# Last layer, dispatch: the normalization of the probabilities on VectorE, and the second bias added as PSUM is emptied

## What was changed

The 128x1024 product with the reciprocal moves from GpSimd to VectorE, directly behind the reciprocal and ahead of the next row maximum; GpSimd has no work left in the stage. The second bias is loaded to all 128 partitions, the products of ones with it go away, and VectorE adds it while it copies the output from PSUM. The load of the next group's weights also waits until the outputs are copied.

```diff
--- before.py
+++ after.py
@@ -2173,8 +2173,7 @@
     with ExitStack() as ctx:
         mem = Memory(nc, ctx, "soft")
         w1, w2 = mem.sb("w1", [P, DK, EG, SHID]), mem.sb("w2", [SHID, EG, D])
-        b1, b2 = mem.sb("b1", [SHID, EG]), mem.sb("b2", [1, EG, D])
-        ones = mem.sb("ones", [1, P])
+        b1, b2 = mem.sb("b1", [SHID, EG]), mem.sb("b2", [P, EG, D])
         mu_g = [mem.sb(f"mu_g{i}", [P, DK, BANK], F32R) for i in range(2)]
         probs = [mem.sb(f"probs{i}", [P, S]) for i in range(2)]
         weights = [mem.sb(f"weights{b}", [P, QT, BANK]) for b in range(B)]
@@ -2184,10 +2183,10 @@
         score = [mem.ps(f"score{i}", [P, S]) for i in range(2)]
         tbank = [mem.ps(f"tbank{i}", [P, BANK]) for i in range(2)]
         bank = [mem.ps(f"bank{i}", [P, BANK]) for i in range(2)]
-        names = ("weights_in ones_set mu_ready score_done max_done exp_done rinv_done probs_done half_done item_done "
-                 "in_copied gelu_done out_copied").split()
-        (weights_in, ones_set, mu_ready, score_done, max_done, exp_done, rinv_done, probs_done, half_done, item_done,
-         in_copied, gelu_done, out_copied) = (mem.sem(n) for n in names)
+        names = ("weights_in mu_ready score_done max_done exp_done rinv_done probs_done half_done item_done "
+                 "in_copied gelu_done out_copied absorbed_sp").split()
+        (weights_in, mu_ready, score_done, max_done, exp_done, rinv_done, probs_done, half_done, item_done,
+         in_copied, gelu_done, out_copied, absorbed_sp) = (mem.sem(n) for n in names)
         half_copied = [mem.sem(f"half_copied{i}") for i in range(2)]
 
         def run(eng, group):
@@ -2200,19 +2199,22 @@
             def _(sp):
                 def load(g):
                     for dst, src, pattern in ((w1[:, :, :, :], w1_d, "a p k e n -> (a p) k e n"), (w2[:, :, :], w2_d, "a p e n -> (a p) e n"),
-                                              (b1[:, :], b1_d, "a p e -> (a p) e"), (b2[:, :, :], b2_d, "a p e n -> (a p) e n")):
+                                              (b1[:, :], b1_d, "a p e -> (a p) e")):
                         index = (bass.ds(g, 1),) + (slice(None),) * (len(src.shape) - 1)
                         sp.dma_start(dst, src[index].rearrange(pattern)).then_inc(weights_in, 16)
+                    sp.dma_start(b2[:, :, :].rearrange("p e n -> p (e n)"),
+                                 b2_d[bass.ds(g, 1), 0, :, :].rearrange("a e n -> (a e n)").partition_broadcast(P)).then_inc(weights_in, 16)
 
                 load(0)
                 with sp.Fori(1, NEG) as g:
                     sp.wait_ge(item_done, g * NI)
+                    sp.sem_inc(absorbed_sp, 1)
+                    sp.wait_ge(out_copied, g * (B * 2))
+                    sp.sem_inc(absorbed_sp, 1)
                     load(g)
 
             @block.tensor
             def _(pe):
-                pe.wait_ge(ones_set, 1)
-
                 def group(it):
                     def scores(u):
                         b, e = divmod(u, EG)
@@ -2266,10 +2268,8 @@
                             pe.wait_ge(gelu_done, it * (B * EG) + b * EG + 2 * c + 2)
                             for j in range(2):
                                 e = 2 * c + j
-                                nc.tensor.matmul(bank[n % 2][:, j * D:(j + 1) * D], ones[0:1, :], b2[0:1, e, :],
-                                                 start=True, stop=False)
                                 last = nc.tensor.matmul(bank[n % 2][:, j * D:(j + 1) * D], hidden[:, e * SS:(e + 1) * SS],
-                                                        w2[:, e, :], start=False, stop=True)
+                                                        w2[:, e, :], start=True, stop=True)
                         last.then_inc(item_done, 1)
 
                     pe.wait_ge(mu_ready, it * 2 + 2)
@@ -2300,8 +2300,6 @@
             @block.vector
             def _(dve):
                 v = nc.vector
-                v.memset(ones[:, :], 1.0).then_inc(ones_set, 1)
-
                 def copy_mu(it):
                     for at_place, part in zip(mu_g, mu_n):
                         v.tensor_scalar(at_place[:, :, :], part[:, :, bass.ds(it * BANK, BANK)], 1.0, None, ALU.mult)\
@@ -2315,13 +2313,16 @@
                     def invert(u):
                         dve.wait_ge(exp_done, it * NU + u + 1)
                         v.reciprocal(rinv[:, u % 4:u % 4 + 1], rsum[:, u % 4:u % 4 + 1]).then_inc(rinv_done, 1)
+                        dve.wait_ge(rinv_done, it * NU + u + 1)
+                        v.tensor_scalar(probs[u % 2][:, :], probs[u % 2][:, :], rinv[:, u % 4:u % 4 + 1], None,
+                                        ALU.mult).then_inc(probs_done, 1)
 
                     def copy_out(x):
                         kind, b, c = x
                         dve.wait_ge(item_done, it * NI + at[x] + 1)
                         dst = results[:, b, bass.ds(it * EG + 2 * c, 2), :]
-                        v.tensor_scalar(dst, bank[at[x] % 2][:, :].rearrange("p (e d) -> p e d", e=2), 1.0, None,
-                                        ALU.mult).then_inc(out_copied, 1)
+                        v.tensor_tensor(dst, bank[at[x] % 2][:, :].rearrange("p (e d) -> p e d", e=2), b2[:, 2 * c:2 * c + 2, :],
+                                        ALU.add).then_inc(out_copied, 1)
 
                     wait(dve, score_done, it * NU)
                     copy_mu(it)
@@ -2374,16 +2375,6 @@
                         finish(x)
 
                 run(act, group)
-
-            @block.gpsimd
-            def _(pool):
-                def group(it):
-                    for u in range(NU):
-                        pool.wait_ge(rinv_done, it * NU + u + 1)
-                        nc.gpsimd.tensor_tensor(probs[u % 2][:, :], probs[u % 2][:, :],
-                                                rinv[:, u % 4:u % 4 + 1].broadcast_to([P, S]), ALU.mult).then_inc(probs_done, 1)
-
-                run(pool, group)
 
 
 def soft_combine_stage(nc, x_sb, xT, mu_n, results, ident):
```

## What the kernel has to compute

```python
logits = jnp.einsum('bnd,des->bnes', x_n, mu_n)
dispatch = jax.nn.softmax(logits, axis=1)
combine = jax.nn.softmax(logits.reshape(B, N, E * S), axis=-1)
slot_in = jnp.einsum('bnd,bnes->besd', x_ln, dispatch)
h = jax.nn.gelu(jnp.einsum('besd,edh->besh', slot_in, W1) + b1[None, :, None, :], approximate=False)
slot_out = jnp.einsum('besh,ehd->besd', h, W2) + b2[None, :, None, :]
out = jnp.einsum('bsd,bns->bnd', slot_out.reshape(B, E * S, D), combine)
```

## Where the time went without the edit

| what | before |
|---|---|
| median of 3 runs | 3579.52 us (3578.13 to 3589.37) |
| profiled execution: time, span | 3578.34 us, 3576.5 us |
| granted TensorE clock, mean of the span | 0.917 |
| PE busy | 2952.2 us (83%) |
| DVE busy | 2157.2 us (60%) |
| ACT busy | 1590.6 us (44%) |
| POOL busy | 1436.8 us (40%) |
| 2950 to 3320 us alone: PE, DVE, ACT, POOL busy | 318.93, 78.94, 92.89, 60.58 us |
| 2950 to 3320 us alone: granted clock | 0.88 |

### Profiler output for the unedited kernel

The page is one execution under the profiler, slowest core; times in us unless marked ns, Lnnn a source line. Parts: engine busy times, 40 slices in busy tenths (PEclk is TensorE's granted clock), DMA queues, the critical chain, the costliest instruction groups (busy, mean ns, idle before and its releaser), DMA issues. The chain is left out here.

```text
span 3576.5 us, 50214 instructions
## 1 busy us (share of the span) xinstructions
PE 2952.2 (83%) x16336; PEld 2312.9 (65%) x16336; DVE 2157.2 (60%) x3738; ACT 1590.6 (44%) x3214; POOL 1436.8 (40%) x1294
## 2 busy tenths in 40 slices
PE   5899998999998279923599999999999828888898
PEld 4666676676676279922477777777777615555787
DVE  5655655556655257635488888888888582222232
ACT  2434444434433034402367777777777512222221
POOL 2644655555544300030166666666666521111000
PEclk9999999999999589956699999999999958888999
DMA  1000000000000232221133333233232200000000
GB/s 72 1 1 1 16 1 2 15 1 1 7 1 1 107 127 98 88 79 41 59 106 107 96 106 114 86 113 111 92 107 95 92 33 1 6 6 6 0 0 24
DMA packets 122608, 180.64 MB, mean 51 GB/s; under 512 B 11108, under 2 KB 95076, under 8 KB 119528
## 3 DMA queue, kind: packets, MB, share of 16 engines
q1 hardware_dynamic: 119272, 168.99, 14.3%
q0 software_dynamic: 3072, 8.39, 0.7%
HBM read 155.33 MB, written 22.02 MB: 50 GB/s over the span
## 5 line engine op out<-in xcount | busy, mean ns | idle before, releaser
L653 POOL TENSOR_TENSOR attn_probs<-attn_probs,attn_rinv 128x1024 f32<-128x1024 f32 (+6 forms) x256 | 355.7, 1396 | 345.4 <-DVE attn_rinv L503 336.2
L581 ACT ACTIVATE attn_probs<-attn_score,attn_nmax 128x1024 f32<-128x1024 f32 (+6 forms) x256 | 213.5, 834 | 241.9 <-DVE attn_nmax L498 239.7
L388 PE MATMUL attn_bank<-attn_pT,attn_V 128*128 128x512 f32 (+3 forms) x832 | 318.7, 535 | 0.9 <-ACT attn_pT L458 0.9
L645 POOL TENSOR_TENSOR attn_rs<-attn_raw,attn_rope 64x512 f32<-64x512 f32 x160 | 238.7, 1492 | 196.8 <-ACT attn_raw L558 190.5
L407 PE MATMUL attn_score<-attn_kT,attn_qT 128*128 128x512 f32 (+3 forms) x1248 | 308.5, 377 | 6.5 <-ACT attn_probs L581 6.5
L1723 ACT ACTIVATE ssm_decay<-ssm_decay,ssm_tab 128x128 f32<-128x128 f32 x1024 | 312.5, 393 | 0.0
L1782 DVE SCALAR_TENSOR_TENSOR ssm_cv<-ssm_xbank,mamba_conv,ssm_cv 128x1021 f32<-128x1021 f32 (+2 forms) x192 | 245.5, 1279 | 92.3 <-ACT ssm_cv L1698 92.0
L417 PE MATMUL attn_tbank<-main_ident,attn_probs 128*128 128x128 f32 x1376 | 202.7, 280 | 76.5 <-DVE attn_pT L456 58.8
L388 PEld LDWEIGHTS attn_bank<-attn_pT,attn_V 128*128 128x128 f32 x832 | 160.1, 197 | 151.2 <-issue 131.0
L1640 PE MATMUL ssm_ybank<-ssm_wout,ssm_yg 128*128 128x256 f32 x1024 | 245.9, 384 | 3.9 <-issue 3.9
L407 PEld LDWEIGHTS attn_score<-attn_kT,attn_qT 128*128 128x128 f32 x1248 | 217.4, 191 | 42.0 <-issue 6.1
(11 more groups left out here) (271 smaller groups left out, 6449.3 us busy)
## 6 DMA issues: line engine op xcount, KB each, us to landing
ssm_decay<-sums_rows SPq DMA_DIRECT2D x128, 512.0 KB, 3.7
ssm_eacb<-decay_rows SPq DMA_DIRECT2D x224, 128.0 KB, 3.1
ffn_w_in<-moe_w_dram SPq DMA_DIRECT2D x16, 1024.0 KB, 6.1
moe_in<-disp_zeros SPq DMA_DIRECT2D x4, 1280.0 KB, 8.5
ffn_rows<-moe_in SPq DMA_DIRECT2D x8, 640.0 KB, 7.2
moe_out<-ffn_result SPq DMA_DIRECT2D x8, 640.0 KB, 6.5
ssm_wx_in<-ssm_wx_dram SPq DMA_DIRECT2D x8, 512.0 KB, 5.4
ssm_wg_in<-ssm_wg_dram SPq DMA_DIRECT2D x8, 512.0 KB, 4.7
```

Of the source, the lines that this page charges most:

```text
L388: last = nc.tensor.matmul(out[:, q0:], V[b][:, j, :], pT[c][:, j, q0:], start=(j == 0), stop=(j == nb - 1))
L581: nc.scalar.activation(probs[u % NP][:, 0:keys_of(i)], score[u % 2][:, 0:keys_of(i)], ACT.Exp, bias=nmax[:, u % NP:u % NP + 1], scale=1.0, ...
L645: nc.gpsimd.tensor_tensor(rs[i][lo:lo + DH // 2, :], raw[i][half, :], rope[half, table, c * BANK:(c + 1) * BANK], ALU.mult).then_inc(sin_d ...
L653: nc.gpsimd.tensor_tensor(row, row, rinv[:, u % NP:u % NP + 1].broadcast_to([P, keys_of(i)]), ALU.mult)\
```

## Measured

The kernel now needs 1.5% less time.

The kernel took 3527.44 us (median of 4 runs, 3526.37 to 3530.15) beside 3578.82 us for the kernel before: ratio 0.9851, 95% interval 0.9832 to 0.9871, or 51 us less. The profiled execution took 3527.75 us with a span of 3526.0 us. The whole difference lies in the dispatch. From its first score product to the first of the stage behind it the profiled execution before took 373.0 us (2947.5 to 3320.5 us of the span), the one after 320.3 us (2949.1 to 3269.4 us), 52.7 us less; the stretches ahead and behind are 1.6 us and 0.6 us longer.

What follows compares the result with a forecast made beforehand. The prediction took TensorE to bound the dispatch, held at its waits by the chain from scores to normalization. It summed 3579.5 - 22 (bias products) - 20 (shorter waits) = 3537 us, range 3520 to 3556 us.

Steps and rivals of the forecast that it cites:

- the products with the row of ones are 25.1 us busy, neighbours overlap a little, so I count 22 us: Dispatch, TensorE: 32 bias products in 64 matmul records, 25.1 us busy together; removing them saves 22 us.
- The normalization on VectorE takes 0.7 us, and a link, each wait for it, shortens by 1.3 us; 20 us for four groups: Dispatch, TensorE's waits: first and last of a group shorten by 1.3 us each, two middle ones vanish; 5.0 us per group.
- the saving isn't lost in a wait: Dispatch, outputs followed by VectorE copies: a shorter output also brings forward the copies and the next reciprocal or group's mu.
- VectorE has room, and the broadcast load hides: Dispatch: VectorE, busy 79 of 370 us, gets some 22 us more; the bias load, needed some steps later, should hide.
- The clock stays as it is: Dispatch: the granted clock, 0.88, is left unchanged in the sum; the range allows for it rising or falling.
- The way to a slower end: Dispatch: normalization over 1.9 us on VectorE delays every exponential, TensorE's clock falls; near 3592 us; chance of slower 0.03.

## Review

### Why the prediction was right, and which term was mis-sized

The prediction was 3537 us in a range of 3520 to 3556 us; measured were 3527.44 us. The forecast gain was 42 us, the measured one 51 us. The direction and both mechanisms held: less work on TensorE, and shorter waits for the normalized probabilities. The sizes did not all hold. In the two profiled executions, whose spans differ by 50.5 us, the products brought 31.8 us where 22 us were counted, and TensorE's other work 3.6 us where nothing was counted. Its idle time brought 17.3 us where 20 us were counted, and the stages outside the dispatch took 2.2 us back. So the total came out closer than its largest term because some of the misses offset others, and that was luck.

**The main cause of the outcome** is that the products of a row of ones with the bias left TensorE, the engine that sets the pace. With this part alone the kernel took 3545.6 us beside 3583.08 us, 36 us less (29 to 43 us). With the normalization on VectorE alone it took 3566.02 us, 17 us less (12 to 23 us).

**The step that failed: "the products with the row of ones are 25.1 us busy, neighbours overlap a little, so I count 22 us".** The row held only the bias products' own records. Bias and output products alternated, and the output products between them became shorter too, from a mean of 517 to 406 ns, without being touched. The eight stretches of both together took 48.6 us before and 16.8 us after. So the term was 31.8 us. The traces divide it so:

- In a stretch at full clock the 16 records of a sequence's bias and output products took 5.07 us (2999.60 to 3004.67 us), the 8 output records that are left take 1.99 us. For 8 such stretches that is 24.6 us of the 31.8 us.
- Of the 24.6 us, some 11 us are the change of row count. With the bias products widened to 64 rows, all else alike, a stretch took 3.71 us in place of 5.07 us (1.36 us, eight times), and the kernel 14 us less (ratio 0.9962, 0.9945 to 0.9978). With one bias product for two outputs, each change of row count still cost 0.19 us in the trace, so the cost goes with the change and not with the product. The Trainium skill says in "TensorEngine Tiling (Array Packing)", section Key Properties, that changing the tiling mode drains TensorE. The 0.19 us between products of one row and of 64 rows would fit that; that these two products are such a change of mode is my reading, and no run here shows it.
- The remaining 14 us are the columns of the bias products themselves at full clock.
- The other 7.2 us of the 31.8 us (31.8 - 24.6) are time at the lower clock. At the end of the first and the last group most of these products ran at half speed. The timeline of TensorE in the kernel before, a pair of output records at full clock and one at half clock, and the window of 3030 to 3040 us, where the granted clock was 0.62:

```profile
3281.01 0.70 PE L2271 MATMUL soft_bank<-soft_w,soft_hidden 64*128 64x256 f32 x2
```

```profile
3315.25 1.22 PE L2271 MATMUL soft_bank<-soft_w,soft_hidden 64*128 64x256 f32 x2
```

```profile
3030.00:3040.00 10.00, 8.47 (x16) 3.63 (x16) 0.69 (x1) 1.88 (x5) 0.00 (x0) 0.62 0.01 2
```

  The pair took 0.70 us at 2.4 GHz and 1.22 us at 1.2 GHz. Fewer records at those places lose less. Beyond the 5.07 us of each stretch at full clock, the kernel before lost 8.1 us in the eight stretches, and with the bias products over 64 rows 3.3 us beyond 3.71 us each. That is one trace of each, so whether the one-row products also bring the fall about stays open.

**"The normalization on VectorE takes 0.7 us, and a link, each wait for it, shortens by 1.3 us; 20 us for four groups": right in kind, 17.4 us in size.** It took 753 ns, against 1893 ns on GpSimd. TensorE's wait for it fell from 32.9 to 15.5 us. The waits of the first steps shortened by 1.2 to 1.5 us, and the eight waits of the middle steps vanished, as forecast. Ahead of the last step 5.2 us were counted for the four groups and 3.1 us came: the wait shortened by 1.2 us in the first group and by only 0.5 to 0.7 us in the others. The output products in front of it had become about 3.5 us shorter, so TensorE came earlier. The chain there no longer ended with VectorE's second copy but with ScalarE's exponential, which the change doesn't move. This bears on another step too, that with a shorter output "the saving isn't lost in a wait": a little of it is. With the bias part alone the wait ahead of the last step rose, from 2.96 to 3.43 us in the third group, and by 1.6 us in all.

In "VectorE: DVE Perf Modes", section Mode 2×_2P, the Trainium skill says that an f32 tensor_scalar in SBUF runs at twice the rate of a tensor_tensor. The trace agrees in direction, with a factor of 1.6: 753 ns beside 1225 ns for a tensor_tensor of 128x1024 on VectorE in the state-space layer.

```profile
L1803 DVE TENSOR_TENSOR ssm_mT<-ssm_decay,mamba_gm 128x1024 f32<-128x1024 f32 x128 | 156.8, 1225 | 45.5 <-ACT ssm_decay L1727 45.5
```

**"VectorE has room, and the broadcast load hides": right.** VectorE's busy time in the dispatch rose from 79 to 103 us of 320 us. The addition took 692 ns, as the copy did. No output waited for the load: TensorE's waits in the dispatch are for ScalarE, VectorE's mu and the probabilities, none for a transfer.

**"The clock stays as it is": it did not.** In the dispatch it was granted at 0.88 before and at 0.91 after. That shows in the 7.2 us of the products and in transposes that the change doesn't touch (40.6 to 36.6 us busy); the sum allowed for neither. The rise goes with the bias products: over the whole span the granted clock was 0.913 to 0.918 in 13 runs of the kernel before, 0.919 to 0.921 in the four runs after, and 0.920 to 0.922 in four runs with the bias part alone. With the normalization alone it was 0.914 to 0.916 in six of seven runs.

**The way to a slower end**, a normalization above 1.9 us that delays the row maximum, did not come: at 753 ns it ended about when the next scores did in the middle steps, the row maximum was late by it only in a group's first step, and the exponential waited 65.3 us for the maximum in all, beside 72.6 us before.

### What to carry to other kernels

A small product that stands between others costs more than its own row says: look at the start-to-start times of its neighbours too, and compare them with the same records where nothing stands between. Take such times from the timeline: where two kinds of records alternate, the sum of their rows counts the overlaps twice (52.6 us here, where the stretches took 48.6 us). A bias added while PSUM is emptied cost nothing here, since the copy was there anyway (692 ns either way), while the products cost the kernel 36 us. Where an f32 normalization lies in the chain ahead of TensorE, the engine that does it in 0.75 us in place of 1.89 us gains only what TensorE waited for, and in this kernel that was half of 32 x 1.14 us.

### What the runs showed of the hardware

- An f32 product over 1 row takes as long as one over 64 rows, apart from the change between them (0.18 and 0.19 us for the weight load, 0.216 us for 256 columns at full clock). Each change between 1 and 64 rows cost 0.19 us, with 256 columns (two records 0.625 us apart, where equal row counts gave 0.43 us) as with 512.
- Removing work from TensorE took more off the time than its share at full clock: 31.8 us where the records at full clock account for 24.6 us, as part of it ran at 1.2 GHz. In single traces the granted clock in the dispatch was 0.86 to 0.89 with the bias products and 0.91 without them. Two traces of kernels that differ in the bias products alone differed by 3.8 us in work that neither touches.
